# 16-dim heads: -max goes into q by a ScalarE copy and a GpSimd addition, one query tile sooner

## The chip, the cores and the metric

The kernel runs on one core of a Trainium2 chip. The metric is the device time of one execution in microseconds, taken over several runs.

## The reference

A decoder of four layers works on x of shape (4, 512, 256), four batches of 512 tokens. Each layer has an attention, a cross-attention and a feed-forward part, each with a layer norm before it and the result added to x. Three of the twelve sublayers have sixteen heads of sixteen dimensions; these are what the change touches:

```python
# L0_xattn (no mask, keys and values from a context)
scores = jnp.einsum('nqhd,nkhd->nhqk', q, k) / jnp.sqrt(jnp.float32(EMBED))
attn = jax.nn.softmax(scores, axis=-1)
out = jnp.einsum('nhqk,nkhd->nqhd', attn, v).reshape(N, L, EMBED)
return out @ Wo.T + bo
# L1_attn (causal, with eps in the sum)
sim = jnp.where(causal_mask, mask_value, sim)
m = jax.lax.stop_gradient(jnp.max(sim, axis=-1, keepdims=True))
e = jnp.exp(sim - m)
...
# L3_attn (causal, with rotary embedding of q and k)
attn = jax.nn.softmax(scores, axis=-1)
```

## The kernel before

The whole decoder is one program. A loop over the four batches runs the sublayers one after the other, each in a block of its own, at whose end all engines meet. `softmax_heads` (line 632) is the block of the three sublayers named above, so it is called twelve times in an execution: four times without a mask (L0_xattn) and eight times causal (L1_attn, and L3_attn with the rotation).

It treats the sixteen heads as eight pairs. For a pair p, `qs` and `ks` hold q and k of both heads, transposed, 64 partitions each. For each of four query tiles of 128, `row_scores` (line 732) makes the scores of both heads on rows, into two PSUM banks, and VectorE takes the negated row maximum of each (`maximum`, line 865; the reductions are line 870). When a pair's eight maxima are there, `split` (line 873) puts them into `spread` as a high and a low part, TensorE transposes these (`put` on TensorE, line 750, products of line 756), and `put` on VectorE (line 884, the addition of line 886) adds the transposed -max, from PSUM, to spare rows of `qs`. The transposed scores (`col_scores`, line 759, products of lines 769 and 774), two pairs behind, then come with the maximum already taken off. ScalarE takes their exp (line 962), and `weigh` (line 778, products of line 788) multiplies by v, four heads at a time, so only in every second pair. `copy_out` (line 934, copies of line 938) copies the result of four heads, once in two pairs, with a bias `guard` in L1_attn.

The row scores and the transposed -max share a ring of three banks, 0 to 2. Each bank use is a turn: eight maxima and one -max per pair, nine turns. `slot` and `put_slot` number them, and `row_read` counts the turns that VectorE has read. The transposed -max of pair p - 1 takes its turn after `PUT_AT` maxima of pair p, that is behind the scores of query tile 2 (tiles are numbered 0 to 3) for `PUT_AT = 6`, and the addition on VectorE stands behind the sixth maximum. For tile t of a pair, TensorE waits until all turns are read that stood in the two banks it is about to fill.

The order on TensorE in pair step p, for each i of 0 to 3, is: `row_scores(p, i)`, in the first two pair steps stacking of q and k or values, `col_scores` of pair p - 2, `weigh` where there is one, and at one i the transposes of -max. ScalarE first copies the stacked q, k and v and then runs the exps in order. At the end of a call, sums of the heads are transposed (`totals`, products of line 800), inverted (line 907), widened into `wide_inverse` (line 909), transposed back (line 806), and multiplied into the output (line 913); then comes the output product (line 812). GpSimd clears `spread`, in L3_attn adds the two parts of the rotation (line 702), fills v's spare columns, adds the output bias to x (line 365; L0_xattn and L3_attn have one) and computes the roots of the next layer norm.

## Time and profile before

| | us |
|---|---|
| median of three runs | 3697.99 |
| lowest, highest | 3681.42, 3699.82 |
| the profiled execution | 3685.17 |
| its span, first to last instruction | 3682.7 |

| engine | busy, share of the span |
|---|---|
| TensorE | 85% |
| VectorE | 52% |
| ScalarE | 33% |
| GpSimd | 11% |

In the rows of a timeline the columns are: start in us from the start of the span, length in us (of all merged instructions together), engine (PE is TensorE's products, PEld its weight loads, DVE is VectorE, ACT ScalarE, POOL GpSimd), line, operation, output and input, count, and in brackets how long the engine had been idle before and what released it. "issue" means that nothing the profile shows was waited for. In a table of stretches they are: the stretch, its length, the busy time (and count) of PE, PEld, DVE, ACT and POOL, the granted clock as a share of full speed, the DMA share and GB/s. In grouped rows the numbers behind the bar are total busy time in us and mean length in ns, then idle time before them with its releasers.

### The profile page before, as it was taken

The page shows a single profiled execution, that of the slowest core. Times are in us where ns is not written, and L with a number is a line of the kernel's source. Part 1 is how long each engine was busy: PE and PEld are TensorE (multiplying, and loading weights), DVE is VectorE, ACT ScalarE, POOL GpSimd, SP SyncE. Part 2 cuts the span into 40 slices and gives each one's busy share as a digit, 9 for nine tenths or more (in the row PEclk, how much of TensorE's full clock was granted, in tenths as well). Part 3 has the DMA queues.
Part 4 walks back from the last instruction along what each step waited for, and adds up shares of the span by engine and source line. Part 5 has one row for each costly group of instructions (what it writes and reads, how often), then busy time and mean ns, then how long its engine had stood idle before and what let it go on. Part 6 is the DMA issues. An engine that isn't in the chain of part 4 may idle for free. (4 is left out here: it accounts for less than half of the span.)

```text
span 3682.7 us, 47587 instructions
## 1 busy us (share of the span) xinstructions
PE 3121.5 (85%) x18001; PEld 2005.2 (54%) x18001; DVE 1907.1 (52%) x4623; ACT 1223.6 (33%) x2323; POOL 421.9 (11%) x417
## 2 busy tenths in 40 slices
PE   4888899779889977988988898897595898888889
PEld 2465654537564544656454565644594554465555
DVE  3665556466565556656556655564111535445353
ACT  0524236252323434322533333153131423323142
POOL 1010201100020111011011101101102011110100
PEclk9989999889999988999998999998797999999999
DMA  4000100200010020011001001101685020201102
GB/s 153 42 29 26 73 12 1 99 15 15 25 74 12 1 99 15 15 37 62 12 32 68 15 15 45 65 1 54 242 300 199 1 97 10 97 9 62 45 15 89
DMA packets 53196, 209.91 MB, mean 57 GB/s; under 512 B 4976, under 2 KB 37616, under 8 KB 41328
## 3 DMA queue, kind: packets, MB, share of 16 engines
q1 hardware_dynamic: 48128, 199.64, 14.4%
q0 software_dynamic: 1536, 4.20, 0.3%
q8 instruction: 153, 2.51, 0.3%
q10 hardware_dynamic: 3312, 3.02, 0.2%
q14 instruction: 67, 0.55, 0.0%
HBM read 187.54 MB, written 19.29 MB: 56 GB/s over the span
## 5 line engine op out<-in xcount | busy, mean ns | idle before, releaser
L870 DVE TENSOR_REDUCE nmax<-psum 128x1 f32<-128x512 f32 (+3 forms) x768 | 391.6, 551 | 153.0 <-PE psum L746 123.1
L324 POOL TENSOR_TENSOR rstd<-rstd,consts 128x1 f32<-128x1 f32 x160 | 94.7, 599 | 1804.3 <-DVE rstd L285 1804.3
L962 ACT ACTIVATE probs_odd<-psum 128x1024 f32<-128x1024 f32 x192 | 155.5, 810 | 219.0 <-PE psum L774 152.3
L741 PE MATMUL psum<-ks,qs 64*128 64x512 f32 (+3 forms) x768 | 172.2, 443 | 62.5 <-DVE nmax L870 60.9
L108 PE MATMUL psum<-select 128*128 128x512 f32 x520 | 192.1, 484 | 33.3 <-PEq L120 33.3
L1941 ACT ACTIVATE exps<-exps,nmax 128x512 f32<-128x512 f32 x256 | 183.2, 716 | 71.6 <-DVE nmax L1887 71.1
L1887 DVE CUSTOM_DVE_ANT_0 exps<-psum,mrows 128x512 f32<-128x512 f32 x256 | 166.1, 689 | 67.8 <-PE psum L1834 64.6
L346 ACT ACTIVATE xc<-psum 128x256 f32<-128x256 f32 x144 | 55.3, 384 | 413.1 <-PE psum L331 413.0
L962 ACT ACTIVATE probs_even<-psum 128x1024 f32<-128x1024 f32 x192 | 153.6, 811 | 93.6 <-PE psum L774 60.9
L741 PEld LDWEIGHTS psum<-ks,qs 64*128 64x128 f32 x768 | 74.3, 185 | 201.0 <-DVE nmax L870 118.4
L788 PE MATMUL psum<-probs_even,v 128*32 128x512 f32 (+3 forms) x768 | 168.0, 517 | 0.7
L788 PE MATMUL psum<-probs_odd,v 128*32 128x512 f32 (+3 forms) x768 | 168.0, 517 | 0.0
L769 PE MATMUL psum<-qs,ks 64*128 64x512 f32 (+3 forms) x768 | 160.1, 408 | 6.8 <-ACT ks L928 5.9
L1845 PE MATMUL psum<-consts,exps 128*128 128x128 f32 x1024 | 138.9, 279 | 4.0 <-DVE arena L1895 1.5
L1845 PEld LDWEIGHTS psum<-consts,exps 128*128 128x128 f32 x1024 | 109.5, 141 | 56.0 <-ACT exps L1941 39.8
L1856 PE MATMUL psum<-arena,v 128*64 128x512 f32 x512 | 134.8, 608 | 3.6 <-ACT arena L1954 3.2
L108 PEld LDWEIGHTS psum<-select 128*128 128x128 f32 x520 | 104.6, 224 | 52.9 <-issue 39.0
L1205 PE MATMUL psum<-qkv_high,xc_parts 128*128 128x512 f32 x384 | 129.3, 412 | 0.0
L2458 PE MATMUL psum<-arena,hidden 128*128 128x256 f32 x512 | 119.6, 379 | 0.0
L1928 POOL TENSOR_TENSOR arena<-consts,inverse 128x1024 f32<-128x1024 f32 x32 | 60.7, 1897 | 495.8 <-PE psum L1865 289.0
L2446 PE MATMUL psum<-xc,arena 128*128 128x512 f32 x256 | 114.6, 595 | 0.0
L1895 DVE COPY arena<-psum 128x512 f32<-128x512 f32 x128 | 88.0, 688 | 46.2 <-PE psum L1856 39.7
(406 smaller groups left out, 6602.0 us busy)
## 6 DMA issues: line engine op xcount, KB each, us to landing
arena<-in_w SPq DMA_DIRECT2D x23, 1028.0 KB, 4.9
arena<-in_w SPq DMA_DIRECT2D x23, 1024.0 KB, 5.4
arena<-in_pack_L_ffn SPq DMA_DIRECT2D x4, 5184.5 KB, 17.4
arena<-in_pack_L_xattn SPq DMA_DIRECT2D x4, 4744.0 KB, 14.2
arena<-in_pack_L_ffn SPq DMA_DIRECT2D x4, 4120.0 KB, 12.5
arena<-in_pack_L_attn SPq DMA_DIRECT2D x5, 2432.0 KB, 8.6
arena<-in_pack_L_attn SPq DMA_DIRECT2D x9, 1280.0 KB, 6.5
arena<-ternary SPq DMA_DIRECT2D x4, 2184.0 KB, 8.6
```

What stands on the lines that cost most here:

```text
L108: pe.matmul(self.psum[:, bank, :], self.select[:, 0, :], self.select[:, 0:BANK // P, :], start=True, stop=True)
L741: mm = pe.matmul(net.psum[:, bank_of(s + j), 0:w], qs[half, p, qt * P:(qt + 1) * P], ks[half, p, 0:w], start=True, stop=not causal)
L769: mm = pe.matmul(net.psum[:, 3 + 2 * (n % 2) + j, lo:T], ks[half, p, kt * P:(kt + 1) * P], qs[half, p, lo:T], start=True, stop=not causal)
L788: mm = pe.matmul(net.psum[u * PITCH:(u + 1) * PITCH, 7, lo:T], v[:, kt, 4 * g + u, :], probs((2 * g + u // 2) * steps + kt)[:, u % 2, lo:T ...
L870: dve.tensor_reduce(nmax[:, p, qt, n % 2:n % 2 + 1], net.psum[:, bank_of(s), 0:w], AX.X, ALU.max, negate=True).then_inc(row_read, 1)
L962: act.activation(probs(n)[:, :, lo:T], net.psum[:, first:first + 2, lo:T], ACT.Exp, scale=scale).then_inc(probs_done, 1)
L1205: mm = pe.matmul(net.psum[:, 2 * slot(n) + h, :], parts[src][:, c, t * P:(t + 1) * P], w[:, j, at:at + BANK], start=c == 0 and i == 0, sto ...
L1845: mm = pe.transpose(net.psum[:, 4 + j, kt * P:(kt + 1) * P], e[:, m % ring, kt * P:(kt + 1) * P], net.ident)
L1856: mm = pe.matmul(net.psum[half, 6, :], v[:, kt, 2 * p + j, :], turned[p % 2][:, kt, j, :], start=kt == 0, stop=kt == NT - 1, tile_position ...
L1887: dve.tensor_tensor_reduce(e[:, m % ring, :], net.psum[:, 2 * (u % 2) + j, :], mrows[:, u % NT, :], -DK ** -0.5, 1e20, ALU.add, ALU.min, n ...
L1941: act.activation(e[:, m % ring, :], e[:, m % ring, :], ACT.Exp, bias=nmax[:, m % ring:m % ring + 1], scale=-1.0, accum_out=total[:, p % 2, ...
L2458: mm = pe.matmul(output(t), hidden[:, n, t * P:(t + 1) * P], W["up"][:, n * D:(n + 1) * D], start=n == 0 and t % 2 == 0, stop=n == chunks ...
```

## The change

The addition on VectorE goes away. ScalarE copies the transposed -max from its PSUM bank into a new tile `lifted`, and GpSimd adds `lifted` to `qs`. `PUT_AT` becomes 4, so the transposes stand behind query tile 1, and the ring's turn of -max comes two maxima sooner. Its bank is free when ScalarE has copied it: `row_read` now counts maxima only, `lifted_done` counts the copies, and `wait_turns` waits for both counts. `col_scores` waits for `put_done`, GpSimd's count. ScalarE's copy stands in front of the exp of key tile 2 (of key tile 1 for the last pair). `wide_inverse` loses its own storage and becomes a view of `lifted`, so the first widening copy waits for the last addition. On GpSimd the additions stand ahead of the bias addition and of the roots. Each half of the semaphores has 40 instead of 36.

```diff
--- before.py
+++ after.py
@@ -39,10 +39,10 @@
 BANK = 512
 BANKS = 8
 WARM_LAYERNORM, WARM_RECIPROCAL, WARM_ROUTER, WARM_TAIL = 12, 8, 12, 2
-PUT_AT = 6
+PUT_AT = 4
 LN_EPS = 1e-5
 MASKED = -1e30
-SEMS = 36
+SEMS = 40
 
 
 WIDTHS = {
@@ -649,6 +649,12 @@
 
         return tiles * (p + 1) + p + (PUT_AT if p + 1 < PAIRS else 0)
 
+    def wait_turns(pe, s):
+        puts = sum(put_slot(i) <= s for i in range(PAIRS))
+        pe.wait_ge(row_read, s + 1 - puts)
+        if puts:
+            pe.wait_ge(lifted_done, puts)
+
     def bank_of(s):
         return ring[s % len(ring)]
 
@@ -663,9 +669,10 @@
         high, low = sb("high", [P, 4, T], F32R) if norm.room is None else norm.room, sb("low", [P, 4, T], F32R)
         nmax, spread = sb("nmax", [P, PAIRS, NT, 2]), sb("spread", [P, 2, NT, P])
         first_probs, second_probs = sb("probs_even", [P, NT, 2, T]), sb("probs_odd", [P, 2, 2, T])
-        inverse, wide_inverse = sb("inverse", [P, 2, NT, 4]), sb("wide_inverse", [P, NT, 4, PITCH])
+        inverse = sb("inverse", [P, 2, NT, 4])
         value = first_probs[:, 0:2, :, :].rearrange("p a j n -> p (a j) n")
-        rotated = o
+        rotated, lifted = o, sb("lifted", [P, T])
+        wide_inverse = lifted[:, :].rearrange("p (t h d) -> p t h d", t=NT, h=4)
 
         def probs(n):
             p, kt = divmod(n, steps)
@@ -677,7 +684,7 @@
             placed, stacked = sem("parts in place"), sem("stacked q or k copied")
             v_done, v_copied = sem("values product"), sem("values copied")
             cleared, scores_done = sem("spread zeroed"), sem("a tile's scores, both heads")
-            row_read = sem("a turn's bank read: maximum taken, or -max put into q")
+            row_read, lifted_done, put_done = sem("a turn's bank read: maximum taken"), sem("-max copied from its bank"), sem("-max put into q")
             split_high, split_done, turned_done = sem("high part of -max"), sem("low part of -max"), sem("-max transposed")
             colscores_done, probs_done = sem("transposed scores"), sem("exp")
             pv_done, o_done = sem("p @ v of four heads over a key tile"), sem("output copied")
@@ -702,6 +709,11 @@
                         pool.tensor_tensor(value[:, n, :], value[:, n, :], rotated[:, n, :], ALU.add).then_inc(value_done, 1)
                 pool.memset(v[:, :, :, HD + 1:], 0.0).then_inc(zeroed, 1)
                 pool.memset(v[:, :, :, HD:HD + 1], 1.0).then_inc(zeroed, 1)
+                for p in range(PAIRS):
+                    pool.wait_ge(lifted_done, p + 1)
+                    if p == 0:
+                        pool.wait_ge(stacked, 1)
+                    pool.tensor_tensor(qs[:, p, :], qs[:, p, :].bitcast(F32), lifted[:, :], ALU.add).then_inc(put_done, 1)
                 add_bias(start, pool, bias_done)
                 roots(norm, pool)
 
@@ -735,7 +747,7 @@
                         pe.wait_ge(stacked, 2 * p + 2)
                     s = slot(p, 2 * qt)
                     if s + 1 >= len(ring):
-                        pe.wait_ge(row_read, s + 2 - len(ring))
+                        wait_turns(pe, s + 1 - len(ring))
                     w = (qt + 1) * P if causal else T
                     for j, half in enumerate(halves):
                         mm = pe.matmul(net.psum[:, bank_of(s + j), 0:w], qs[half, p, qt * P:(qt + 1) * P], ks[half, p, 0:w],
@@ -751,7 +763,7 @@
 
                     pe.wait_ge(split_done, p + 1)
                     s = put_slot(p)
-                    pe.wait_ge(row_read, s - len(ring) + 1)
+                    wait_turns(pe, s - len(ring))
                     for t in range(NT):
                         mm = pe.transpose(net.psum[:, bank_of(s), t * P:(t + 1) * P], spread[:, p % 2, t, :], net.ident)
                     mm.then_inc(turned_done, 1)
@@ -759,7 +771,7 @@
                 def col_scores(n):
                     p, kt = divmod(n, steps)
                     if kt == 0:
-                        pe.wait_ge(row_read, put_slot(p) + 1)
+                        pe.wait_ge(put_done, p + 1)
                     if n >= 2:
                         pe.wait_ge(probs_done, n - 1)
                     else:
@@ -795,7 +807,7 @@
                     if g:
                         pe.wait_ge(scaled, g)
                     else:
-                        pe.wait_ge(row_read, turns)
+                        wait_turns(pe, turns - 1)
                     for t in range(NT):
                         mm = pe.transpose(net.psum[:, 0, t * P:(t + 1) * P], o[:, g, t * P:(t + 1) * P], net.ident)
                     mm.then_inc(totals_done, 1)
@@ -872,7 +884,7 @@
 
                 def split(p):
 
-                    dve.wait_ge(row_read, slot(p, tiles - 1) + 1)
+                    dve.wait_ge(row_read, tiles * (p + 1))
                     m = nmax[:, p, :, :]
                     if p >= 2:
                         dve.wait_ge(turned_done, p - 1)
@@ -880,11 +892,6 @@
                     dve.tensor_copy(both[:, :, :, SPARE].bitcast(F32R), m).then_inc(split_high, 1)
                     dve.wait_ge(split_high, p + 1)
                     dve.tensor_tensor(both[:, :, :, SPARE + 1], m, both[:, :, :, SPARE], ALU.subtract).then_inc(split_done, 1)
-
-                def put(p):
-                    dve.wait_ge(turned_done, p + 1)
-                    dve.tensor_tensor(qs[:, p, :], qs[:, p, :].bitcast(F32), net.psum[:, bank_of(put_slot(p)), :],
-                                      ALU.add).then_inc(row_read, 1)
 
                 if rope:
                     for n in range(len(table)):
@@ -898,15 +905,14 @@
                 for p in range(PAIRS):
                     for n in range(tiles):
                         maximum(p, n)
-                        if n == PUT_AT - 1 and p:
-                            put(p - 1)
                     split(p)
-                put(PAIRS - 1)
                 for g in range(GROUPS):
                     dve.wait_ge(totals_done, g + 1)
                     dve.reciprocal(inverse[:, g % 2, :, :], net.psum[:, 0, :].rearrange("p (t h d) -> p t h d", t=NT, d=PITCH)[:, :, :, HD]).then_inc(inverse_done, 1)
                     dve.wait_ge(inverse_done, g + 1)
-                    dve.tensor_copy(wide_inverse[:, :, :, :].rearrange("p t h d -> p (t h) d"),
+                    if g == 0:
+                        dve.wait_ge(put_done, PAIRS)
+                    dve.tensor_copy(wide_inverse.rearrange("p t h d -> p (t h) d"),
                                     inverse[:, g % 2, :, :].rearrange("p t h -> p (t h)").unsqueeze(2).broadcast_to([P, NT * 4, PITCH]))\
                        .then_inc(widened, 1)
                     dve.wait_ge(spread_done, g + 1)
@@ -931,6 +937,12 @@
                     act.wait_ge(v_done, t + 1)
                     act.activation(v[:, t, :, 0:HD], net.psum[:, 7, 0:D].rearrange("p (h d) -> p h d", h=H), ACT.Copy).then_inc(v_copied, 1)
 
+                def lift(p):
+                    act.wait_ge(turned_done, p + 1)
+                    if p:
+                        act.wait_ge(put_done, p)
+                    act.activation(lifted[:, :], net.psum[:, bank_of(put_slot(p)), :], ACT.Copy).then_inc(lifted_done, 1)
+
                 def copy_out(g):
 
                     act.wait_ge(pv_done, steps * (g + 1))
@@ -944,6 +956,8 @@
                 copy_stack(1)
                 for p in range(2):
                     for i in range(steps):
+                        if p == 1 and i == 2:
+                            lift(0)
                         if i % 2 == 0:
                             copy_stack(2 + 3 * p + i // 2)
                         else:
@@ -953,6 +967,8 @@
                 for n in range(PAIRS * steps):
                     p, kt = divmod(n, steps)
                     lo = kt * P if causal else 0
+                    if p + 2 < PAIRS and kt == 2 or p + 2 == PAIRS and kt == 1:
+                        lift(p + 1)
                     act.wait_ge(colscores_done, n + 1)
                     if p % 2 and kt >= 2:
                         act.wait_ge(pv_done, p // 2 * steps + kt - 1)
```

## Rows read from the trace of the kernel before

**Rows 1.** The page: busy time of each engine, and the granted clock in slices.

```profile
PE 3121.5 (85%) x18001; PEld 2005.2 (54%) x18001; DVE 1907.1 (52%) x4623; ACT 1223.6 (33%) x2323; POOL 421.9 (11%) x417
...
PEclk9989999889999988999998999998797999999999
```

**Rows 2.** Busy times in a stretch of two pairs, without mask and causal.

```profile
128.64:141.93 13.29, 10.73 (x77) 3.90 (x74) 12.01 (x23) 8.58 (x10) 0.00 (x0) 1.00 0.01 1
303.78:315.86 12.08, 10.66 (x136) 6.02 (x137) 8.83 (x23) 6.09 (x9) 0.00 (x0) 1.00 0.01 1
```

**Rows 3.** Instruction groups by line and shape, VectorE and ScalarE.

```profile
L886 DVE TENSOR_TENSOR qs<-qs,psum 128x512 fp32r<-128x512 f32 x96 | 65.7, 684 | 41.3 <-PE psum L756 41.3
...
L938 ACT ACTIVATE o<-psum 128x512 f32<-128x512 f32 x32 | 19.0, 594 | 21.6 <-PE psum L788 21.6
...
L1954 ACT ACTIVATE arena<-psum 128x512 f32<-128x512 f32 x32 | 18.9, 589 | 27.3 <-PE psum L1856 27.3
...
L1941 ACT ACT_TABLE_LOAD x4 | 5.1, 1283 | 56.1 <-PEq L120 56.1
```

**Rows 4.** Timeline, call without mask, pair without p @ v.

```profile
142.47 2.57 DVE L870 TENSOR_REDUCE nmax<-psum 128x1 f32<-128x512 f32 x4 [0.25 <-PE psum L741]
...
143.22 0.19 PEld L741 LDWEIGHTS psum<-ks,qs 64*128 64x128 f32 x2 [0.99 <-DVE nmax L870]
...
144.10 1.03 ACT L962 ACTIVATE probs_even<-psum 128x1024 f32<-128x1024 f32 x1
144.96 0.68 DVE L886 TENSOR_TENSOR qs<-qs,psum 128x512 fp32r<-128x512 f32 x1
145.10 0.19 PEld L741 LDWEIGHTS psum<-ks,qs 64*128 64x128 f32 x2 [0.80 <-DVE nmax L870]
...
145.64 1.29 DVE L870 TENSOR_REDUCE nmax<-psum 128x1 f32<-128x512 f32 x2
```

**Rows 5.** Timeline, the pair before it, with p @ v.

```profile
138.72 0.69 DVE L886 TENSOR_TENSOR qs<-qs,psum 128x512 fp32r<-128x512 f32 x1 [0.53 <-PE psum L756]
```

**Rows 6.** Timeline, causal call, pair without p @ v.

```profile
305.51 0.76 DVE L870 TENSOR_REDUCE nmax<-psum 128x1 f32<-128x256 f32 x2 [0.44 <-PE psum L746]
...
305.99 0.18 PEld L741 LDWEIGHTS psum<-ks,qs 64*128 64x128 f32 x2 [0.34 <-DVE nmax L870]
...
306.79 0.42 PEld L756 LDWEIGHTS psum<-consts,spread 128*128 128x128 f32 x4
...
307.14 0.60 ACT L962 ACTIVATE probs_even<-psum 128x512 f32<-128x512 f32 x1
...
307.68 0.19 PEld L741 LDWEIGHTS psum<-ks,qs 64*128 64x128 f32 x2 [0.47 <-DVE nmax L870]
...
308.35 1.29 DVE L870 TENSOR_REDUCE nmax<-psum 128x1 f32<-128x512 f32 x2
```

**Rows 7.** GpSimd additions: timeline in a rotation, and the group of line 365.

```profile
2856.11 0.68 DVE L893 TENSOR_TENSOR o<-psum,arena 128x512 f32<-128x512 f32 x1
...
2856.95 1.26 POOL L702 TENSOR_TENSOR probs_even<-probs_even,o 128x512 f32<-128x512 f32 x1 [3.99 <-DVE o L893]
...
2867.01 3.57 DVE L896 TENSOR_TENSOR low<-probs_even,high 128x512 fp32r<-128x512 f32 x4
2867.24 1.59 POOL L702 TENSOR_TENSOR probs_even<-probs_even,o 128x512 f32<-128x512 f32 x1 [2.17 <-DVE o L893]
...
L365 POOL TENSOR_TENSOR x<-x,arena 128x1024 f32<-128x1024 f32 x20 | 48.9, 2445 | 16.5 <-POOLq L120 16.5
```

**Rows 8.** Timeline, end of a call without mask.

```profile
155.68 0.69 DVE L886 TENSOR_TENSOR qs<-qs,psum 128x512 fp32r<-128x512 f32 x1 [1.36 <-PE psum L756]
...
157.47 0.43 DVE L909 COPY wide_inverse<-inverse 128x512 f32<-128x512 f32 x1
```

**Rows 9.** Timeline, end of a causal call: transposes of -max released by the split.

```profile
328.64 0.17 DVE L882 TENSOR_TENSOR spread<-nmax,spread 128x8 f32<-128x8 f32 x1
328.87 0.42 PEld L756 LDWEIGHTS psum<-consts,spread 128*128 128x128 f32 x4 [0.39 <-DVE spread L882]
```

## Prediction

> **What bounds the kernel now.** The page comes first: TensorE is busy for 85% of the span, VectorE for 52% [rows 1]. That is an average over twelve sublayers per batch, of which three (the attentions with 16-dim heads, four batches, so twelve calls) hold the changed code. The stretches tell more. In two pairs of the form without a causal mask VectorE is busy 12.01 of 13.29 us; in two causal pairs it is 8.83 of 12.08 us, and TensorE 10.66 [rows 2]. The reader is tempted to conclude that VectorE is the bound without a mask, and that an addition of 684 ns taken off it 96 times [rows 3] gives back 65.7 us. The timelines say otherwise, and they are read with the ring in mind: row scores and the transposed -max pass through three banks in turn, two maxima per query tile, one turn for -max, so nine turns per pair.
>
> Without a mask, a pair whose step holds no p @ v (call S1 the start of the maxima of query tile 1, at 142.47): maxima of tiles 1 and 2 run without a gap for 2.57 us, then comes the addition at 144.96, and the maxima of tile 3 at 145.64 [rows 4]. TensorE could send tile 3's scores only at 145.10, since their two banks are those of tile 2, and VectorE starts 0.54 us behind them, exactly when the addition ends. So the addition stands in a gap that the ring makes. In the next pair p @ v lies between the steps; VectorE is idle for 0.53 us in front of the addition, waiting for TensorE's transposes [rows 5]. There TensorE's own queue sets the pace. The causal pair shows the first pattern with more idle time [rows 6].
>
> **The change, part by part.** *The addition leaves VectorE, and -max moves from after tile 2 to after tile 1.* The waits on the ring move with it. Before, tile 2's scores needed only the first maximum of tile 1, and tile 3's needed both of tile 2. After, tile 2's scores need both maxima of tile 1 (-max has taken a turn), and tile 3's only the first of tile 2, with the copy. From the rows: from the start of a couple of maxima to the next scores is 0.75 us where the first of them releases (142.47 to 143.22), and 1.35 us where both do (the second couple of the four starts 1.28 behind 142.47, at 143.75; scores at 145.10); scores to maxima is 0.54 [rows 4]. Before, S1 to tile 3's maxima is 1.28 + 1.35 + 0.54 = 3.17. After: 1.35 + 0.54 (tile 2) + 0.75 + 0.54 (tile 3) = 3.18. The gap of about 0.6 us only moves ahead of tile 2, and the pair gains nothing: VectorE is idle where it added before. In the pairs with p @ v, TensorE issues the same products in another order; the gain is zero too.
>
> Causal pair without p @ v: before, 305.51 to 308.35 = 2.84 [rows 6]. After, tile 2's scores wait for both maxima of 256 (0.76 busy plus 0.1) and for -max on TensorE (it follows a step's scores by 0.80, 305.99 to 306.79), both about 0.86; 0.67 to the maxima; then the first maximum of 384, an estimated 0.6, and 0.67 again: 0.86 + 0.67 + 0.60 + 0.67 = 2.80, a gain of 0.04. With p @ v the addition ends where the scores of tile 3 arrive, a gain of 0.05 at most.
>
> *A ScalarE copy of 128x512 from PSUM is added, 96 times.* Nearest row: the copy of o, 594 ns; 96 of them are 57 us, on an engine busy for 33% [rows 1, 3]. Copies of the same kind (line 1954) run among the exps of line 1941, which carry four table loads in the whole run, so none is added [rows 3]. The copy lies in front of the exp of key tile 2. Without a mask it would start at 144.10, where that exp starts now in the pair that also copies o, and end at 144.69; tile 3's scores are due at 145.11, so it is hidden [rows 4]. In the causal pair that also copies o, it starts at 307.14 and ends at 307.73, the scores follow at about 307.84, against 307.68 before: 0.16 late [rows 6]. Two such pairs in each causal call, and the guard bias that makes the copy of o longer is in half of these calls; without it I put 0.07. Per causal call: -0.04 for pair 2, +0.32 or +0.14 for pairs 4 and 6 together, -0.15 for pairs 3, 5 and 7 together. That is +0.13 in four calls and -0.05 in four, 0.3 us in all: zero.
>
> *A GpSimd addition of 128x512, 96 times.* Its row is 1.26 us, 0.16 after its releaser, and 1.59 where VectorE worked beside it on two SBUF tensors [rows 7]. Who waits: the first transposed scores of the next pair. In the causal pair, copy to 307.73, addition 307.89 to 309.15, scores at 309.27, with 0.12 for their release; they follow the next pair's first row scores, by today's timeline at about 309.4 and by the above at 309.55 (estimated from 308.35 + 0.8 + 0.25 and the 0.16). The slack is 0.28 us, it just holds; without a mask it is 0.56 by the same reckoning. If one took the contended row, 0.05 us would show. So zero, with a bound of 0.1 per such pair, 3 us in all. The Trainium skill (GPSIMD Engine Reference, Engine selection) advises against this placement: two-input elementwise work is about twice as slow there. The trace agrees, 1.26 against 0.684 us [rows 3, 7]; the rule changes the price of the step, and the slack above already uses the measured one.
>
> *The end of each call.* wide_inverse now shares the storage of lifted, so its first copy waits for the last addition. Today: the transposes are seen at 155.68, the widening copy at 157.47 [rows 8]. After: lift 155.68 to 156.27, GpSimd 156.43 to 157.69, the widening copy at about 157.75. That is 0.28 us later, and it passes on through the products that wait for it, since TensorE's queue is in order. 12 x 0.28 = 3.3 us. The bias addition on GpSimd, at the call's start so far, now runs beside this copy in eight calls; as a bound it costs what contention cost above, 0.33 x 8 = 2.6 us. The same skill page (Key points) says that GpSimd contends with VectorE instructions that have two SBUF inputs or use both ports; [rows 7] show the former, 1.59 against 1.26 us. The maxima read PSUM, so by this rule the 96 additions stay at 1.26.
>
> *Extra waits on TensorE.* Scores now often have a second wait, already satisfied, behind the one that releases. The nearest row has just this form: the transposes of -max were released by the first of two waits, 0.06 us after it (328.64 + 0.17 to 328.87) [rows 9]. A single wait takes no less to within 0.02 in the ring's releases: 145.10 is 0.06 behind the end of the maxima, 142.47 + 2.57 [rows 4]. So zero. For the other end I take an estimate of one more such release time and half of it, 0.09, for each of nine released steps in twelve calls, 9.7 us.
>
> *Other edits.* Four more semaphores are cleared by one range instruction on GpSimd at the start of a block, ahead of work that nobody waits for: nothing. In pair 1, ScalarE and TensorE build the stacked q and k, and the scores of tile 3 keep their place: nothing. No DMA moves.
>
> Sum: 0 + 0 + 3.3 = +3 us, with costs of up to 15 us more and gains of perhaps 5. The profiled execution took 3685.17 us (span 3682.7), so it would be 3688. The three runs have the median 3697.99, 12.8 above it, which gives 3701. The runs spread over 18 us, so I forecast 3698, between the two and nearer the median.
>
> **The rivals.** (1) *VectorE's time does come back.* If the ring's gap closed, for instance because a freed bank lets tile 2's scores leave earlier than I read, the three pairs without p @ v give 0.65 us each in twelve calls, 23 us, and with the +3 the time is 3678; with the other pairs too, 3655. For it speaks VectorE at 90% in [rows 2]; against it the equality of 3.17 and 3.18, and VectorE's idle time in [rows 5]. 9%.
> (2) *GpSimd's chain becomes the wait, slower.* Copy, addition and release stand where one VectorE instruction stood. The point from which this decides is an addition of over 1.54 us (1.26 plus the slack of 0.28). At 2.4 us, the mean of the bias addition of twice the size [rows 7], the causal pairs that copy o lose 0.9 each, two per call, and the end of the call 1.1: 2.9 x 12 = 35 us, 3733. Against it: sixteen additions of this very shape at 1.26 to 1.59. 7%.
> (3) *The extra waits cost at their upper bound*, with contention at the end: +3 + 9.7 + 2.6, 3710. 14%.
> (4) *The granted clock falls in other places.* The slices show a granted clock of 7 to 9 tenths [rows 1], so some stretches run at 1.2 instead of 2.4 GHz, and moved idle time could shift them, by either sign. It takes 1.5 us in each of the twelve calls, all to one side, to reach 18. 6%, half each.
> (5) The change doesn't do what it says: the order of the queues is plain in the diff. 1%, no change.
> The forecast: 63%.
>
> **How the numbers follow.** The runs of one kernel differ by 18 us, and about 0.5% (18.5 us) is what can be told from no change. Rival 1 holds faster (9%, and 3% of rival 4, less the part of rival 1 that falls within 0.5%): 0.10. Slower: rival 2, 3% of rival 4, and a part of rival 3 on top of the spread: 0.15. The rest, 0.75, is no change. The range reaches from 3680 (the forecast less the spread, with the upper part of rival 1) to 3716 (rival 3 plus part of the spread); rival 2 is left out.
>
> **What would show each step.** In the profile after: the maxima of tile 2 without a mask preceded by some 0.6 us idle, released by TensorE, and none ahead of tile 3; the two-pair period still 13.3 us without a mask and 12.1 causal, with VectorE's busy time down by 1.4 to 10.6; the copy near 0.59 and the addition near 1.26; transposed scores not waiting for qs; the widening copy waiting for GpSimd for 0.3 us. A period of under 12.9 would refute the reading of the ring, and scores released by GpSimd would show rival 2.

## The result and the profile after

| | before | after |
|---|---|---|
| median of the runs of this comparison, us | 3694.93 | 3742.41 |
| lowest, highest | 3681.42, 3699.82 | 3741.39, 3743.47 |
| span of the profiled execution, us | 3682.7 | 3739.1 |
| mean granted clock of TensorE | 0.944 | 0.929 |
| the twelve calls together, us | 1096.5 | 1143.1 |
| without mask (4), L1_attn (4), L3_attn (4) | 365.5, 341.6, 389.4 | 391.9, 345.5, 405.7 |

The changed kernel is slower: ratio 1.0134, interval 1.0106 to 1.0162, 47.5 us by the medians. The profiled executions differ by 56.4 us, of which 46.6 lie in the twelve calls (from the clearing of `spread` to the roots at the end of each) and 9.8 outside them.

One statement ahead of the prediction is wrong, and one term of the sum rests on it: L3_attn has no bias addition on GpSimd in its calls. It is the first sublayer of its loop and the bias reaches x in the layer norm. Only the four calls of L0_xattn have line 365.

The page after, engines and granted clock by slices, to be read against [rows 1]:

```profile
PE 3158.6 (84%) x18001; PEld 2022.2 (54%) x18001; DVE 1856.3 (50%) x4527; ACT 1276.2 (34%) x2419; POOL 544.5 (15%) x513
...
PEclk9989999889999988999998899998797998999999
```

The instruction counts are those that the diff promises: 96 fewer on VectorE, 96 more on ScalarE and on GpSimd, none on TensorE. Yet TensorE is busy 37 us longer over the same 18001 products. The groups by line and shape show two things that the following sections explain: VectorE now waits ahead of the maxima, and the widening copy (line 915) has a longer mean, 598 ns against 427 before.

```profile
L882 DVE TENSOR_REDUCE nmax<-psum 128x1 f32<-128x512 f32 x384 | 247.1, 685 | 102.6 <-PE psum L753 63.8 <-PE psum L758 38.6
...
L716 POOL TENSOR_TENSOR qs<-qs,lifted 128x512 fp32r<-128x512 f32 x96 | 122.7, 1278 | 654.6 <-ACT lifted L944 654.6
L944 ACT ACTIVATE lifted<-psum 128x512 f32<-128x512 f32 x96 | 57.6, 600 | 49.7 <-PE psum L768 48.6
L915 DVE COPY lifted<-inverse 128x512 f32<-128x512 f32 x48 | 28.7, 598 | 5.9 <-POOL qs L716 4.6
```

The stretches of the four calls without a mask, in the kernel before and then after (length, busy time and count of each engine, granted clock, DMA share, GB/s):

```profile
90.57:179.78 89.21, 76.72 (x418) 36.80 (x417) 58.43 (x111) 47.59 (x60) 4.19 (x4) 1.00 0.12 48
718.12:809.48 91.36, 79.41 (x418) 38.21 (x417) 58.44 (x111) 47.60 (x60) 4.19 (x5) 0.96 0.12 47
...
1974.01:2067.61 93.60, 81.11 (x418) 37.66 (x417) 58.43 (x111) 47.59 (x60) 4.20 (x4) 0.95 0.11 46
```

```profile
89.07:187.03 97.96, 83.95 (x418) 39.97 (x417) 55.70 (x103) 51.95 (x68) 14.48 (x13) 0.91 0.11 44
729.62:826.66 97.04, 82.55 (x418) 39.05 (x417) 55.65 (x103) 51.96 (x68) 14.46 (x12) 0.93 0.11 44
...
2006.26:2106.09 99.83, 85.07 (x418) 39.98 (x417) 55.69 (x103) 51.96 (x68) 14.46 (x12) 0.90 0.11 43
```

The same 418 products take 3 to 7 us more of TensorE's time per call, and the granted clock is lower by 0.03 to 0.09 in every one of the four calls (the third call of each kernel is left out here). The ring, on the other hand, behaves as forecast. The timeline of a pair without p @ v after the change, comparable with [rows 4]:

```profile
114.50 0.66 PE L768 MATMUL psum<-consts,spread 128*128 128x128 f32 x4
115.72 0.19 PEld L753 LDWEIGHTS psum<-ks,qs 64*128 64x128 f32 x2 [0.80 <-DVE nmax L882]
...
116.26 2.57 DVE L882 TENSOR_REDUCE nmax<-psum 128x1 f32<-128x512 f32 x4 [0.60 <-PE psum L753]
...
117.00 0.19 PEld L753 LDWEIGHTS psum<-ks,qs 64*128 64x128 f32 x2 [0.99 <-DVE nmax L882]
```

VectorE stands idle for 0.60 us ahead of tile 2's maxima, released by TensorE, and not at all ahead of tile 3's (the four maxima are one run of 2.57 us). Stretches of both kernels that carry the rest of the argument; first two in the kernel after, then one in the kernel before:

```profile
115.16:120.57 5.41, 2.86 (x16) 1.24 (x17) 4.74 (x10) 4.39 (x5) 1.28 (x1) 1.00 0.00 0
118.33:131.63 13.30, 10.74 (x73) 3.91 (x74) 10.87 (x21) 9.67 (x12) 2.56 (x2) 1.00 0.00 0
```

```profile
117.95:122.08 4.13, 2.13 (x13) 0.94 (x12) 4.06 (x9) 2.53 (x3) 0.00 (x0) 1.00 0.00 0
```

The two-pair period at full clock is 13.30 us, against 13.29 before [rows 2]. What did change is the stretch in which TensorE has only scores to make, between the transposes of -max and the next p @ v. It was 4.13 us, because the transposes stood in the midst of the steps without p @ v; it is 5.41 us now, because they stand ahead of those steps. In the second half of the next stretch of this kind, two pairs on, the clock falls: two products of row scores take 0.80 instead of 0.50 us (same timeline).

```profile
130.29 0.50 PE L753 MATMUL psum<-ks,qs 64*128 64x512 f32 x2 [0.55 <-DVE nmax L882]
...
131.63 0.80 PE L753 MATMUL psum<-ks,qs 64*128 64x512 f32 x2 [0.60 <-issue]
```

At the end of the call, comparable with [rows 8]:

```profile
157.93 0.60 ACT L944 ACTIVATE lifted<-psum 128x512 f32<-128x512 f32 x1 [0.55 <-PE psum L768]
...
158.60 1.28 POOL L716 TENSOR_TENSOR qs<-qs,lifted 128x512 fp32r<-128x512 f32 x1 [4.05 <-ACT lifted L944]
...
159.84 2.35 POOL L365 TENSOR_TENSOR x<-x,arena 128x1024 f32<-128x1024 f32 x1
159.99 2.48 DVE L915 COPY lifted<-inverse 128x512 f32<-128x512 f32 x1 [0.39 <-POOL qs L716]
162.52 0.72 PEld L818 LDWEIGHTS psum<-consts,lifted 128*128 128x128 f32 x4 [3.10 <-DVE lifted L915]
162.52 1.12 PE L818 MATMUL psum<-consts,lifted 128*128 128x128 f32 x4 [2.79 <-DVE lifted L915]
```

The widening copy waited 0.39 us for the last -max addition, as expected. Then it took 2.48 us where it took 0.43 before, and ended at 162.47, with the bias addition of GpSimd that had started 0.15 us ahead of it and ended at 162.19. TensorE was idle for 2.79 us, and its next products (1.12 us) ran at half clock (0.66 at full clock before).

### The profile page after: what moved, and what is told of

Same layout as the page of the kernel before. It is cut to its first block and busy times, and to the rows that moved or that the text cites. A ratio compares the mean times of both kernels' runs of the same rounds, so it can differ in the third digit from the quotient of the medians.

```text
span 3739.1 us, 48019 instructions
## 1 busy us (share of the span) xinstructions
PE 3158.6 (84%) x18001; PEld 2022.2 (54%) x18001; DVE 1856.3 (50%) x4527; ACT 1276.2 (34%) x2419; POOL 544.5 (15%) x513
## 5 line engine op out<-in xcount | busy, mean ns | idle before, releaser
L716 POOL TENSOR_TENSOR qs<-qs,lifted 128x512 fp32r<-128x512 f32 x96 | 122.7, 1278 | 654.6 <-ACT lifted L944 654.6
L800 PE MATMUL psum<-probs_even,v 128*32 128x512 f32 (+3 forms) x768 | 178.6, 546 | 0.6
L800 PE MATMUL psum<-probs_odd,v 128*32 128x512 f32 (+3 forms) x768 | 178.6, 546 | 0.0
```

Of the source, the lines that this page charges most:

```text
L716: pool.tensor_tensor(qs[:, p, :], qs[:, p, :].bitcast(F32), lifted[:, :], ALU.add).then_inc(put_done, 1)
L800: mm = pe.matmul(net.psum[u * PITCH:(u + 1) * PITCH, 7, lo:T], v[:, kt, 4 * g + u, :], probs((2 * g + u // 2) * steps + kt)[:, u % 2, lo:T ...
```

## The experiments

Two causes were thus on the table, the hold at the end of the call and the clock inside the pairs, with a third, the shared storage. The rival was that the two-engine path itself (copy, GpSimd addition, extra waits) costs the time. The last two columns are from the profiled execution: the length of the twelve calls together, and the time at half clock in them and in the whole execution. The latter is summed from the granted-clock records of each trace; a record that begins in a call is counted whole.

| kernel | median, us | ratio to before [95%] | calls, us | half clock, calls / all, us |
|---|---|---|---|---|
| before | 3694.93 | 1 | 1096.5 | 58 / 418 |
| after | 3742.41 | 1.0134 [1.0106, 1.0162] | 1143.1 | 150 / 532 |
| bias_first | 3733.93 | 1.0117 [1.0093, 1.0141] | 1133.4 | 140 / 524 |
| own_storage | 3738.69 | 1.0127 [1.0102, 1.0153] | 1131.9 | 146 / 547 |
| both_apart | 3734.77 | 1.0124 [1.0090, 1.0158] | 1129.9 | 139 / 517 |
| before_put4 | 3720.50 | 1.0084 [1.0059, 1.0109] | 1129.1 | 156 / 535 |
| apart_put6 | 3718.14 | 1.0080 [1.0050, 1.0109] | 1126.0 | 109 / 465 |
| before_put4_fill | 3692.99 | 1.0010 [0.9996, 1.0024] | 1106.6 | 61 / 445 |
| before_fill | 3687.53 | 0.9996 [0.9980, 1.0012] | 1096.4 | 34 / 396 |
| apart_fill | 3696.72 | 1.0018 [1.0003, 1.0034] | 1111.1 | 82 / 430 |
| after_fill | 3716.72 | 1.0067 [1.0039, 1.0095] | 1132.4 | 112 / 465 |
| apart_fill_tile2 | 3702.37 | 1.0033 [1.0014, 1.0052] | 1106.5 | 95 / 478 |
| before_bias_late | 3696.66 | 1.0019 [1.0000, 1.0037] | 1117.0 | 109 / 471 |

Each ratio is against runs of the kernel before on the same chip (their medians: 3687.1 to 3694.9), so kernels from different comparisons are compared by their ratios. The granted clock differs from one execution to the next (22 runs of the kernel before on one chip: 3677.3 to 3708.3 us), so differences of some 10 us in the last two columns show little by themselves.

**bias_first: the bias addition goes ahead of the additions of -max.**

```diff
                 pool.memset(v[:, :, :, HD:HD + 1], 1.0).then_inc(zeroed, 1)
+                add_bias(start, pool, bias_done)
                 for p in range(PAIRS):
...
-                add_bias(start, pool, bias_done)
                 roots(norm, pool)
```

> The changed kernel with the bias addition on GpSimd back at the start of the call, ahead of the additions of -max. Theory A (the first widening copy of a call is held by the bias addition that runs beside it on GpSimd): the eight copies of 2.48 us fall to 0.43, which gives back 8 x 2.05 = 16 us, so about 3726 against 3742. Theory B (that copy is slow because it writes storage that GpSimd and ScalarE have just used): it stays at 2.48 and nothing is given back. If the half-clock stretches at the end of the calls come from TensorE's wait of 2.8 us for this copy, another 5 to 10 us go with it.

The copy's group in this kernel:

```profile
L915 DVE COPY lifted<-inverse 128x512 f32<-128x512 f32 x48 | 20.5, 427 | 5.9 <-POOL qs L717 4.7
```

The copies' total fell from 28.7 to 20.5 us, although they still write the storage that GpSimd and ScalarE have just used. So the hold is the bias addition's, and theory B is out. It is 8.2 us = 4 x 2.05, in four calls and not in eight as I wrote: half of what I expected, for the reason given above. The wait of 4.7 us for the last addition stays. The median went down by 8.5 us, but the two intervals overlap, so it is the trace that carries this. It leaves some 39 of the 47.5 us unexplained.

**own_storage: `wide_inverse` gets its own tile, and its wait goes.**

```diff
-        wide_inverse = lifted[:, :].rearrange("p (t h d) -> p t h d", t=NT, h=4)
+        wide_inverse = sb("wide_inverse", [P, NT, 4, PITCH])[:, :, :, :]
...
-                    if g == 0:
-                        dve.wait_ge(put_done, PAIRS)
```

> The changed kernel with wide_inverse in storage of its own again and without its wait for the last addition; the bias addition stays behind the additions of -max. Theory A: the copy would now be issued 0.1 to 0.4 us sooner, and still overlaps the GpSimd queue, so it is held by the last addition of -max or by the bias addition: it stays long (1 to 3 us) in all twelve or in eight calls and the time stays within 5 us of 3742. Theory B: 0.43 us in all calls, about 3722.

The timeline of the same place:

```profile
163.29 1.28 POOL L716 TENSOR_TENSOR qs<-qs,lifted 128x512 fp32r<-128x512 f32 x1 [4.72 <-ACT lifted L942]
...
164.32 0.54 DVE L913 COPY wide_inverse<-inverse 128x512 f32<-128x512 f32 x1
...
164.52 2.55 POOL L365 TENSOR_TENSOR x<-x,arena 128x1024 f32<-128x1024 f32 x1
```

The copy no longer has a wait of its own, so it now runs into the last addition of -max. It starts 0.25 us before that addition ends (163.29 + 1.28 = 164.57) and ends 0.29 us behind it, after 0.54 us. The bias addition plays no part in the 0.54: the first widening copy of all twelve calls takes 0.53 to 0.54 us, also in the causal calls and in both_apart, where no bias addition is near. The bias addition, recorded 0.20 us behind the copy's start, takes 2.55 instead of 2.35, so here GpSimd's instruction is the one that is held up. The copy held for 2.05 us and the one held for 0.11 us differ in how much of a GpSimd instruction that started first was left, 2.20 against 0.25 us. They differ in storage too, but bias_first showed 0.427 us with the shared one. I had expected a hold of 1 to 3 us. The calls are 11.2 us shorter than in the changed kernel; the median, 3.7 us down, can't be told from it.

**both_apart: both edits together** (the two diffs above).

> Both: the bias addition first and storage of its own. Theory A: as with the bias addition first, about 3724, unless the copy now runs into the last addition of -max (up to 1 us in each of twelve calls). What is then left over the kernel before, some 25 to 30 us, is the granted clock by my reading: TensorE's products at half clock in new places, not engine work. The rival for that rest: the ScalarE copy and the waits for it cost it in the pair steps; then the two-pair period at full clock would be above 13.3 us.

Both repairs at the end of the call leave 1.24%. So the end of the call isn't where most of the time went; I had expected 3724 and got 3734.77. The rival for the rest, copy and waits in the pair steps, would have needed a period above 13.3 us. At full clock two pairs take:

```profile
1395.41:1408.70 13.29, 10.73 (x72) 3.98 (x73) 10.85 (x21) 9.66 (x12) 2.55 (x2) 1.00 0.00 0
```

So in the calls without a mask this rival is out.

**before_put4: the kernel before, with nothing changed but the place.** The addition stays on VectorE.

```diff
-PUT_AT = 6
+PUT_AT = 4
```

> The kernel before with only the place of -max moved: behind query tile 1, the addition still on VectorE. By the ring, the addition now falls on top of the gap ahead of tile 2 or next to it: the gap of 0.6 us ahead of tile 2 takes the addition in, so the two-pair period stays at 13.3 us and the time within 10 us of the kernel before, if the granted clock stays. If the clock falls with the place of -max alone, the time is 20 to 30 us above it with a mean clock of about 0.93. If the addition does not fit the gap: three pairs x 12 x 0.6 = 22 us slower at a clock of 0.94.

No ScalarE copy, no GpSimd addition, no extra wait, no shared storage, and it loses 0.84%, some 31 us by its ratio. The first call without a mask, and in the second one two pairs at full clock:

```profile
90.56:186.03 95.47, 83.72 (x418) 38.85 (x417) 58.76 (x111) 47.91 (x60) 4.19 (x4) 0.91 0.11 45
753.82:767.11 13.29, 10.74 (x73) 3.89 (x74) 12.05 (x23) 8.68 (x10) 0.00 (x0) 1.00 0.00 0
```

The call is 95.47 us at a clock of 0.91, against 89.21 at 1.00 before. Where the clock is full the period is 13.29 us as before, so the addition on VectorE fits the gap. The place of -max alone takes the clock away.

**apart_put6: both_apart, with -max at its old place** (the copy ahead of the exp of key tile 3). The diff is against both_apart.

```diff
-PUT_AT = 4
+PUT_AT = 6
...
-                        if p == 1 and i == 2:
+                        if p == 1 and i == 3:
                             lift(0)
...
-                    if p + 2 < PAIRS and kt == 2 or p + 2 == PAIRS and kt == 1:
+                    if p + 2 < PAIRS and kt == 3 or p + 2 == PAIRS and kt == 1:
                         lift(p + 1)
```

> The ScalarE copy and the GpSimd addition, with -max at its old place behind query tile 2 (the copy now in front of the exp of key tile 3), the bias addition first and storage of its own for wide_inverse. If the place of -max is what makes the granted clock fall, the stretches at half clock inside the twelve calls come back from 139 us towards the 58 us of the kernel before, the mean clock to about 0.94, and the time to 3685 to 3700. If it is the copy and the addition on the other engines that cost, it stays at 3720 to 3735.

The first call without a mask and the second, and in the first two pairs and the start of one:

```profile
91.22:182.14 90.92, 79.37 (x418) 38.27 (x417) 54.08 (x103) 51.75 (x68) 14.41 (x13) 0.98 0.12 47
...
725.72:821.00 95.28, 84.02 (x418) 39.21 (x417) 54.09 (x103) 51.74 (x68) 14.41 (x12) 0.93 0.11 45
...
134.05:147.58 13.53, 11.23 (x73) 4.03 (x73) 10.88 (x21) 9.66 (x12) 2.56 (x3) 1.00 0.01 1
```

```profile
134.64 0.19 PEld L781 LDWEIGHTS psum<-qs,ks 64*128 64x128 f32 x2 [0.40 <-POOL qs L717]
```

The clock comes back in part (0.98 in two of these calls, 0.93 in the other two; 0.938 over the execution), and the chain of copy and GpSimd addition now becomes a wait: TensorE's queue stands for 0.40 us until `qs` is there, and the two-pair period is 13.53 us. Over the execution its weight loads wait 60 times for line 717, 29.5 us in all. The L1_attn calls take 87.40 to 87.43 us in three of four, at the clock of 0.97 at which those of the kernel before take 85.86 and 85.98. So the time I expected, 3685 to 3700, was missed (3718): at the old place the two-engine path is too slow; at the new place the clock suffers. This kernel is no proof of either cause by itself, since it has both a better place and a new wait.

**before_put4_fill: before_put4, with work added for TensorE.** In the steps without p @ v the products of the transposed scores are issued twice, with the same result: 13 steps per call, two more products each.

```diff
-                def col_scores(n):
+                def col_scores(n, times=1):
...
-                    for j, half in enumerate(halves):
-                        mm = pe.matmul(net.psum[:, 3 + 2 * (n % 2) + j, lo:T], ks[half, p, kt * P:(kt + 1) * P], qs[half, p, lo:T],
-                                       start=True, stop=not causal)
+                    for r in range(times):
+                        for j, half in enumerate(halves):
+                            mm = pe.matmul(net.psum[:, 3 + 2 * (n % 2) + j, lo:T], ks[half, p, kt * P:(kt + 1) * P], qs[half, p, lo:T],
+                                           start=True, stop=not causal or r + 1 < times)
...
-                            col_scores(n)
                             last_p, last_kt = divmod(n - 1, steps)
+                            col_scores(n, 1 if p >= PAIRS or n and last_p % 2 else 2)
```

> The kernel before with -max moved behind query tile 1, and in the steps that hold no p @ v the transposed scores' products issued twice into the same banks (the same result, some 0.25 us more of TensorE's work in a step where it is idle for 0.55 us). Theory C: the clock falls because those steps follow each other with TensorE lightly used, since the transposes of -max no longer stand among them; with the extra products the half-clock stretches inside the calls fall from 156 us to under 60 and the time from 3720 to 3690 to 3700. If the clock has another cause, the half-clock stretches stay near 150 us and the time is 3720 or up to 12 us above.

More work, less time: from 1.0084 to 1.0010, and half clock in the calls from 156 to 61 us. A wait or a storage conflict would not go away by adding products; the half clock does. The first call without a mask:

```profile
90.95:180.37 89.42, 79.71 (x444) 39.41 (x443) 58.53 (x111) 47.96 (x60) 4.20 (x5) 1.00 0.12 48
```

**before_fill: the same products added to the kernel before.**

> The kernel before with the same extra products and nothing else. Theory C: its 58 us at half clock inside the calls fall too, by half or more, which would give back up to 15 us of the 3690: 3675 to 3690. If the extra products lie on the path that sets the pace, 5 to 15 us slower. If they do nothing either way, the same.

0.9996, nothing gained or lost, but that is a balance. In the profiled executions the four calls without a mask get shorter, 365.5 to 357.6 us, since their half clock goes. In the causal calls the products cost time. An L1_attn call at full clock, in the kernel before and with the products:

```profile
896.98:981.85 84.87, 75.89 (x674) 44.89 (x673) 45.65 (x111) 37.79 (x60) 1.93 (x3) 1.00 0.05 17
```

```profile
267.50:353.33 85.83, 78.05 (x700) 46.35 (x699) 45.87 (x111) 37.49 (x60) 1.94 (x3) 1.00 0.05 17
```

That is 0.96 us more, an estimated 8 us over eight causal calls if L3_attn pays the same. So the filler repairs the move; it isn't a gain by itself, and it has a price.

**apart_fill and after_fill: the same products added to both_apart and to the changed kernel.**

> The ScalarE copy and the GpSimd addition behind query tile 1, bias addition first, storage of its own, and the same extra products. Theory C: from 3735 to 3690 to 3705, with the half-clock stretches inside the calls from 139 us to under 60. If engine work is what costs, it stays above 3725.

> The changed kernel as it is, with the transposed scores' products issued twice in the steps without p @ v. By the runs so far its cost has two parts that add: the granted clock, which these products repair, and the first widening copy held by the bias addition, which stays (8 x 2.05 = 16 us, and 0.3 us in each call for the wait for the last addition). So 3696.7, the time of the apart variant with the same products, plus 16 to 20: 3713 to 3717. If the long copy cost nothing of its own, 3697 to 3700.

apart_fill came into the range I gave (3696.72), though half clock in its calls is 82 us and not under 60. after_fill came into its range (3716.72) in part by luck, since the 16 us that I put down for the long copy are 8.2. The first call without a mask in before_fill, in apart_fill and in after_fill:

```profile
90.42:179.81 89.39, 79.64 (x444) 39.43 (x443) 58.45 (x111) 47.69 (x60) 4.19 (x4) 1.00 0.12 48
```

```profile
90.17:179.61 89.44, 79.69 (x444) 39.37 (x443) 53.79 (x103) 52.00 (x68) 14.47 (x12) 1.00 0.12 48
```

```profile
91.49:184.43 92.94, 81.17 (x444) 40.44 (x443) 55.74 (x103) 52.00 (x68) 14.51 (x13) 0.98 0.12 46
```

The first two are the decisive pair, and before_put4_fill stands beside them with 89.42 us. At the same clock of 1.00 and with equal products, the kernel with the addition on VectorE takes 89.39 us and that with the copy, the GpSimd addition and the new place 89.44, although VectorE is busy for 4.66 us less. The ring takes it all. In the third, the end of the call is as in the changed kernel and costs 3.5 us with its clock. By the ratios after_fill is 0.49% above apart_fill, 18 us: 6.9 for the hold (8.2 less the 12 x 0.11 that apart_fill has), 12 x 0.35 = 4.2 for the wait, and the remainder, by my reading, the clock behind them (112 against 82 us at half clock in the calls).

**apart_fill_tile2: the same idea with the extra products in one place only.** Behind tile 2, two further issues of the products in the steps of the even pairs, in place of one in each step. The diff is against apart_fill.

```diff
-                            col_scores(n, 1 if p >= PAIRS or n and last_p % 2 else 2)
+                            col_scores(n, 3 if p < PAIRS and p % 2 == 0 and i == 2 else 1)
```

> Copy and addition on the other engines, bias first, own storage, -max behind tile 1; the extra products in one step only: two extra issues behind tile 2 in each pair without p @ v, about 0.45 us, where the kernel before has its transposes of -max. If it is the transposes' missing place among the lightly used steps that lets the clock fall, this alone brings the half-clock time inside the calls from 139 us to 60 to 80 and the time to 3695 to 3705. If the amount of TensorE's work in those steps matters and not its place, it gives about half of what the four steps gave: 3710 to 3720.

```profile
90.66:179.90 89.24, 78.09 (x430) 37.90 (x429) 53.78 (x103) 51.82 (x68) 14.44 (x13) 1.00 0.12 48
```

Products at the place from which the transposes were taken, 12 more in a call instead of 26, give the calls without a mask their full clock again, 89.24 us at 1.00. The time is in the range that I gave for the place, and not in that for the amount. Half clock in all calls is 95 us, more than I expected. All calls together are 1106.5 us against 1111.1 in apart_fill, and the two ratios can't be told apart. No run puts these 12 products next to p @ v, so how much is the place and how much the amount isn't separated.

**before_bias_late: the kernel before, with the bias addition started late,** behind the last transposes of -max. This puts the hold alone into a kernel that has nothing else of the change.

```diff
+                pool.wait_ge(turned_done, PAIRS)
                 add_bias(start, pool, bias_done)
```

> The kernel before with only the bias addition on GpSimd moved to the end of the call, behind the last transposes of -max. It starts at about 155.8 on the time line of before and lasts 2.35 us, while the first widening copy comes at 157.5. Theory A (a copy issued while GpSimd runs an addition waits for its end): the copy lasts 1.0 instead of 0.43 us in eight calls, 5 us in all, 3692. If only storage shared with GpSimd is held: 0.43 us, no change.

```profile
155.79 2.37 POOL L365 TENSOR_TENSOR x<-x,arena 128x1024 f32<-128x1024 f32 x1 [63.27 <-PE psum L757]
...
157.54 0.90 DVE L910 COPY wide_inverse<-inverse 128x512 f32<-128x512 f32 x1
```

The addition starts 1.75 us ahead of the copy and ends at 158.16; the copy, 0.90 instead of 0.43 us, ends at 158.44, 0.28 us behind it. In the changed kernel too the copy ends 0.28 us behind the addition (162.47 and 162.19), though it began 2.20 us before that one's end, and in own_storage 0.29 us behind the last addition of -max, having begun 0.25 us before its end. So the hold lasts for what is left of the GpSimd instruction when the copy comes. Only four calls have it, not the eight that I expected. The median moved by 0.19%, with an interval that begins at no change. The calls of the profiled execution are 20.5 us longer than those of before, of which the four holds are 1.9; half clock in them is 109 against 58 us. I can't say from one execution whether the late addition brought that.

## Why the prediction was wrong, point by point

It said 3698 (3680 to 3716), no change at 0.75; the time is 3742, outside the range.

*The ring* was read rightly. The gap of 0.6 us moved from ahead of tile 3 to ahead of tile 2 (0.60 and 0), the period is 13.30 where 13.3 was forecast (VectorE's part of it 10.87, not 10.6), and at equal clock the calls are equal (89.39 and 89.44). The 65.7 us taken from VectorE turned into idle time ahead of the maxima: 102.6 us in their 512-wide group where it had 35.2. Rival 1 is out.

*The ScalarE copy and the GpSimd addition* have the forecast prices, 0.600 (0.594) and 1.278 us (1.26), and the path's slack held: no transposed scores waited for `qs`; in the changed kernel only the widening copy waited for line 716. The copy did hold up tile 3's scores in two pairs of each causal call, 10.1 us of TensorE's waiting over 16 times, but much of that stood there as the ring's gap before: two pairs of L1_attn at full clock went only from 12.08 to 12.17 us. The L1_attn calls are 86.33 to 86.43 us against 85.86 and 85.98 in the calls of before with the same clock of 0.97: 0.4 to 0.6 each, the end-of-call wait included. That is near the forecast 0.13 + 0.28. Rival 2 didn't happen in the changed kernel; apart_put6 shows that it lay near, at the old place.

*The wait at the end of each call*, forecast at 0.28, is 0.39 in the call shown and 0.35 in the mean (5.9 us idle before the copies, 1.7 before the change, over twelve).

*The term that was mis-sized* is "as a bound it costs what contention cost above, 0.33 x 8 = 2.6 us". The row I took it from, 1.59 against 1.26, is the loss of a GpSimd instruction beside VectorE instructions with two SBUF inputs; nothing in it bounds what a VectorE copy loses when GpSimd has started first. Measured: 2.05 us in each of four calls, 8.2 us, plus TensorE's idle time, and in the call shown half clock behind it. (Eight calls were wrong too, by the error on L3_attn named above.) The rows of three kernels (2.48, 0.90 and 0.54 us for the same copy, with 2.20, 0.62 and 0.25 us of a GpSimd addition left) fit one rule: the copy can't finish before the addition that started first has ended. The Trainium skill (SBUF — State Buffer, SBUF: two separate sides) calls the port pair of VectorE and GpSimd an exclusive lock, for VectorE instructions in a two-port mode or with two SBUF inputs: the one that starts first holds it for the whole instruction, while the other blocks. The traces agree, with the copy's end 0.28 to 0.29 us behind the addition's in all three.

*The step that failed*, and that carries most of the time, is the sentence "In the pairs with p @ v, TensorE issues the same products in another order; the gain is zero too", and with it the sum, which has no term for the clock. before_put4 prices the place alone at 0.84%, 31 of the 47.5 us. The order isn't neutral. The transposes of -max, about 0.65 us of TensorE's time, stood among the steps that have only scores, and broke them up; moved one tile forward they stand next to p @ v, where TensorE is busy anyway, and the stretch with scores only grows from 4.13 to 5.41 us. In such a stretch TensorE is busy for 2.86 of 5.41 us, and in the second of them in the call shown the granted clock falls from 2.4 to 1.2 GHz (0.50 to 0.80 us for two products of row scores). That these stretches bring the fall is shown by the runs with added products; what exactly decides it is not. This was rival 4, to which I gave 6%, half to each side, because I looked only at idle time that moves and asked for 1.5 us per call without a reason for a sign. The sign could be read from the change: it takes work out of TensorE's thinnest stretch. The Trainium skill (TensorE: Matmul & The Clock Gate, Part 1: The HAM clock gate) says that the throttled state is the default, and that it is activity that releases it. The runs agree, since duplicated products lift the clock of the first call without a mask from 0.91 to 1.00.

Step by step through the runs: the added products take the changed kernel from 1.0134 to 1.0067 (0.67%, 25 us, net of their own cost), separating the end of the call takes it to 1.0018 (0.49%, 18 us), and 0.22%, 8 us, remain to before_fill at 0.9996. In both_apart the same products bring 1.06%, in before_put4 0.74%. In the profiled executions apart_fill's causal calls are 14.7 us longer than those of before_fill, and its calls without a mask as long. Part of it is engine work: at full clock an L1_attn call takes 86.36 against 85.83 us. The rest I put down to 82 against 34 us of half clock.

Two sums of the rivals don't follow from the forecast, which already holds the +3: less rival 1's 23 us it gives 3675 and not 3678, while rival 3's 3710 is 3698 + 9.7 + 2.6. Neither changes the outcome.

*What stays open.* How the clock's cost is shared between the kinds of calls isn't settled: the calls of L3_attn keep stretches of half clock in every kernel, before_fill included, whose 34 us all lie there. By the medians both_apart is 14 us above before_put4 (3734.77 and 3720.50, with intervals that overlap), while their calls are equally long (1129.9 and 1129.1); no run settles whether the two-engine path costs something there. The 9.8 us outside the calls were not traced to an event; half clock there is 382 us against 360. And the two repairs at the end of the call show in the trace, while their ratios (1.0117, 1.0127, 1.0124) can't be told apart.

No version beats the kernel before; before_fill equals it.

## What to carry to other kernels

When work is taken off an engine, first ask whether it stood in a gap that something else makes; then it gives nothing, here 65.7 us of busy time. When work of TensorE is moved, even some 0.65 us of transposes, look at what the stretch that it leaves still holds: if TensorE is busy for about half of it, as here, the move can cost the clock, and a run of the old kernel with the new place alone tells it for one line of diff. Don't let a long GpSimd addition on SBUF start just ahead of a VectorE copy within SBUF that TensorE waits for.

## What was unexpected of the hardware

A VectorE copy of 128x512 within SBUF, 0.43 us alone, took 2.48 us when a GpSimd addition of 128x1024 had started 0.15 us earlier; when only 0.62 or 0.25 us of a GpSimd addition were left, it took 0.90 or 0.54 us. In all three it ended 0.28 to 0.29 us behind the addition. And 26 more products per call made a kernel 27 us faster (before_put4, 3720.50 to 3692.99), while the same 26 left the time of the kernel before as it was (0.9996).
